# GpSimd's start in a three-layer interaction tower: the order of 78 gathers and of the first loads

## What was changed

The indices of block 1 are loaded before the rows of block 0 are saved, instead of after. `x3` and the first unit of `xroll` for tile 1 are loaded between the early and the late part of tile 0's `xbc`, and the other three units behind it in the order 1, 3, 2 instead of 3, 1, 2. Of block 1's gathers, 31 come ahead of layer 0 of tile 1, 4 within layer 0 of tile 2, and 4 behind it.

```diff
+            load_ids(1)
             save_rows(0)
-            load_ids(1)
             sp.wait_ge(xT_saved, XT_SAVES * 16)
             load_x3(0, 0)
             for k in (0, 3, 1, 2):
                 load_unit0(0, 0, k)
             load_early(0, 0)
+            load_x3(0, 1)
+            refill_units0(0, 0, 0, (0,))
             load_late(0, 0)
-            load_x3(0, 1)
-            refill_units0(0, 0, 0, (0, 3, 1, 2))
+            refill_units0(0, 0, 0, (1, 3, 2))
             sp.wait_ge(w_lo_ready, 3)
             load_early(0, 1)
             load_x3(0, 2)
...
-            BLOCK1 = (14, 26)
+            BLOCK1 = (31, 35)
             pool.wait_ge(idx_in, 16)
             gather(range(FIELDS))
             pool.wait_ge(transposed, XT_HALVES)
             pool.wait_ge(idx_in, 32)
             gather(range(BLOCK1[0]))
             layer0(0, 1)
```

## The program it belongs to

```python
e = jnp.stack([tbl_0[ids[:, 0]], tbl_1[ids[:, 1]], ...], axis=1)      # 2048 x 39 x 16
x0 = xk = e
for idx, (W, b) in enumerate(params):                                 # 128 outputs each
    z = jnp.einsum('bhd,bkd,hks->bsd', x0, xk, W) + b[None, :, None]
    z = jax.nn.relu(z)
    if idx != n_layers - 1:
        half = z.shape[1] // 2
        xk = z[:, :half, :]
        direct.append(z[:, half:, :])
    else:
        direct.append(z)
logit = jnp.sum(jnp.concatenate(direct, axis=1), axis=-1)             # sum over the 16
h = jnp.concatenate([logit, dense_ctx], axis=1)
h = jnp.maximum(h @ W_top1 + b_top1, 0.0)
h = jnp.maximum(h @ W_top2 + b_top2, 0.0)
y = h @ W_top3
```

## Baseline

| what | value |
|---|---|
| time, median of 3 (lowest to highest) | 2602.71 us (2600.61 to 2603.34) |
| the profiled execution | 2603.77 us, span 2602.0 us |
| PE busy | 2462.4 us, 95% |
| DVE busy | 2210.3 us, 85% |
| ACT busy | 1099.5 us, 42% |
| POOL busy | 1747.1 us, 67% |
| DMA | 513.26 MB, mean 197 GB/s |
| PE busy tenths, 40 slices of 65 us | 0568899999999999999999999999999999999999 |
| granted PE clock, same slices | 9889899999999999999999999999999999999999 |
| gathers, L448 | x624, mean 953 ns |
| PE busy from 300 us to 400 us | 98.79 us |

### One profiled run, no edit

The page is one execution under the profiler, slowest core; times in us unless marked ns, Lnnn a source line. Parts: engine busy times, 40 slices in busy tenths (PEclk is TensorE's granted clock), DMA queues, the critical chain, the costliest instruction groups (busy, mean ns, idle before and its releaser), DMA issues.

```text
span 2602.0 us, 27653 instructions
## 1 busy us (share of the span) xinstructions
PE 2462.4 (95%) x7872; PEld 1478.6 (57%) x7872; DVE 2210.3 (85%) x1873; ACT 1099.5 (42%) x1284; POOL 1747.1 (67%) x1262
## 2 busy tenths in 40 slices
PE   0568899999999999999999999999999999999999
PEld 0335466666666666666666666666666665666643
DVE  1467799999999999999999989999999999999950
ACT  0233344444444444444444444444444444444422
POOL 5467678677867778676767867676767877645210
PEclk9889899999999999999999999999999999999999
DMA  7847477778866687877766887777667887667310
GB/s 207 240 132 220 133 234 207 213 191 223 229 206 199 199 239 193 211 207 236 202 212 201 208 228 201 214 203 242 202 189 212 214 218 214 215 206 219 122 49 0
DMA packets 302381, 513.26 MB, mean 197 GB/s; under 512 B 31481, under 2 KB 67182, under 8 KB 302348
## 3 DMA queue, kind: packets, MB, share of 16 engines
q1 hardware_dynamic: 281420, 505.77, 66.4%
q0 software_dynamic: 20928, 7.12, 2.8%
HBM read 489.05 MB, written 32.06 MB: 200 GB/s over the span
## 4 chain that ended last, share of the span: by engine, by line
PE 79%; POOL 10%; issue 4%; DMA 2%; DVE 2%; SPq 1%; ACT 1%; ACTq 0%; POOLq 0%; DVEq 0%
PE z L858 39%; PE z L825 12%; PE z L827 11%; PE z L826 11%; POOL emb L448 6%; POOL sprod L481 2%; PE z L881 2%; POOL p_lo L488 2%; DMA xroll<-x_transposed 1%; DVE p_lo L741 1%; PE z L955 1%; ACT p_hi L606 1%; SPq L313 1%; PE tp L819 1%; PE z L943 0%
## 5 line engine op out<-in xcount | busy, mean ns | idle before, releaser
L858 PE MATMUL z<-prod,w 128*128 128x512 f32 x2816 | 1307.6, 594 | 0.0
L606 ACT ACTIVATE p_hi<-sprod 128x1024 fp32r<-128x1024 f32 x576 | 588.3, 1021 | 865.7 <-DVE sprod L734 857.6
L825 PE MATMUL z<-p_hi,w_hi 128*128 128x512 f32 (+1 forms) x1536 | 854.8, 556 | 79.1 <-DVE p_lo L741 41.4
L734 DVE TENSOR_TENSOR prod<-z,xbc 128x1024 f32<-128x1024 f32 x704 | 849.8, 1215 | 0.0
L741 DVE TENSOR_TENSOR p_lo<-sprod,p_hi 128x1024 fp32r<-128x1024 f32 x576 | 705.6, 1225 | 140.7 <-ACT p_hi L606 136.4
L858 PEld LDWEIGHTS z<-prod,w 128*128 128x128 f32 x2816 | 535.2, 190 | 451.2 <-issue 401.1
L734 DVE TENSOR_TENSOR sprod<-z,xbc 128x1024 f32<-128x1024 f32 x576 | 709.9, 1233 | 90.3 <-ACT z L573 59.7
L488 POOL TENSOR_TENSOR p_lo<-sprod,p_hi 120x1024 fp32r<-120x1024 f32 x189 | 450.0, 2381 | 440.1 <-ACT p_hi L589 439.3
L448 POOL DMA_INDIRECT emb<-tbl,idx x624 | 594.9, 953 | 204.5 <-issue 174.8
L827 PE MATMUL z<-p_hi,w_lo 128*128 128x512 f32 (+1 forms) x1536 | 610.4, 397 | 0.0
L826 PE MATMUL z<-p_lo,w_hi 128*128 128x512 f32 (+1 forms) x1536 | 609.0, 396 | 0.0
(11 more groups left out here) (52 smaller groups left out, 326.9 us busy)
## 6 DMA issues: line engine op xcount, KB each, us to landing
xbc<-x_transposed SPq DMA_DIRECT2D x192, 768.0 KB, 10.8
xroll<-x_transposed SPq DMA_DIRECT2D x192, 512.0 KB, 10.8
xbc<-x_transposed SPq DMA_DIRECT2D x192, 512.0 KB, 10.4
xbc<-x_transposed SPq DMA_DIRECT2D x64, 1024.0 KB, 8.1
x_transposed<-xT SPq DMA_DIRECT2D x64, 312.0 KB
xroll<-x_transposed SPq DMA_DIRECT2D x64, 256.0 KB, 12.9
xbc<-x_transposed SPq DMA_DIRECT2D x64, 256.0 KB, 11.8
x<-x_transposed SPq DMA_DIRECT2D x192, 80.0 KB
```

The lines of the kernel that those rows point to most:

```text
L606: nc.scalar.activation(p_hi[:, u.buf, :, :], sprod[:, :, :], ACT.Copy).then_inc(hi_ready, 1)
L734: nc.vector.tensor_tensor(out[:, 0:n, :], xk[:, :].unsqueeze(1).to_broadcast([P, n, COLS]), xbc[:, b, c:c + n, :], ALU.mult).then_inc(read ...
L825: nc.tensor.matmul(out, w_hi, hi, start=start, stop=False)
L858: last = nc.tensor.matmul(z[:, :], w[n][:, ch - SPLIT_CHUNKS[n], :], prod[:, u.buf, j, :], start=start, stop=stop)
```

## Expected

TensorE is busy all the time from about 300 us, so only prologue losses can be won: about 18 us of waits, less 1 to 3 us lost to competition, net about 17; 2602.7 - 17 = 2585.7, predicted 2586 us (2579 to 2595).

## On the chip

The edit saved 0.78% of the run time.

The changed kernel takes 2580.88 us, median of 4 runs (2580.33 to 2583.95), against 2601.81 us (2600.61 to 2603.34) for the kernel before in 4 runs: 20.9 us less. The ratio is 0.9922, with a 95% interval from 0.9904 to 0.9939. The forecast was 2586 us, within 2579 to 2595.

A forecast was written before the change was run, and what follows sets the result against it.

The forecast's parts named there:

- Only the prologue could be won: Whole program: TensorE is busy all the time from about 300 us, so only what the prologue loses can be won.
- About 18 of VectorE's 19.7 us come back: First step: moving 8 and 9 gathers away returns about 18 of the 19.7 us VectorE idles behind ScalarE.
- the 21.2 us by which GpSimd would be early: First step: gathers removed ahead of ScalarE's two waits save 10.0 and 21.2 us in sum, against waits of 10.09 and 23.0.
- The gathers fit where GpSimd was idle: GpSimd before layer 0 of tile 1: 31 gathers run from near 57 to near 97 us; layer 0 starts near 98.
- The contrary case: Gathers while SyncE fills queues: at twice their cost, 31 end near 135 us, time near 2611 us; slower given 0.03.
- Little of the earlier start is kept: Layer 0 of tile 1 starts 9 us earlier, little kept, since tile 2's layer 0 waits for a 13.84 us load.
- One to three microseconds lost to the gathers' competition with the loads: Prologue loads: the extra gathers compete with the queued loads, estimated 1 to 3 us lost.
- The forecast of 17 us: Whole kernel: net gain of about 17 us, later steps moving along unchanged, 2602.7 to 2585.7 us.

## Looking back

### Why the prediction came out right, and where its terms were off

**The main cause.** In the kernel before, ScalarE read two products of GpSimd's layer 0 in the first step (TensorE's stretch from its first product for layer 2 to the transposes of block 1) only after GpSimd had issued 12 and 13 gathers of 1.25 us each ahead of them. It waited 10.09 and 12.92 us, VectorE idled 8.44 and 11.27 us for ScalarE's results, and TensorE 17.5 us for VectorE's and GpSimd's. Moving 8 and 9 of these gathers to a place where GpSimd had stood idle took the waits down to 0.22 and 0.39 us and TensorE's step from 58.8 to 38.0 us. With the split of the gathers changed alone the kernel took 2581.73 us, 20.6 us less than before; with the early indices and the new order of the loads alone, 2599.74 us, 2.6 us less. The whole change gives 20.9 us. With eight gathers put back ahead of the first of the two products the changed kernel took 6.4 us more, and with nine put back ahead of the second 9.8 us more. So the gathers' place is the cause of nearly all of it, shown by both halves of the change and by both waits.

**Only the prologue could be won: right.** From the end of the first step on, all of the program came about 22.5 us earlier in the trace, and behind it only 0.2 us were won or lost: 22.5 us earlier at the end of the step, 22.6 us at the late transposes (2218.4 against 2241.0 us), 22.4 us in the spans. It is not always so exact: with the gathers moved alone the end of the step came 19.7 us earlier and the late transposes 21.1 us, and these 1.4 us were not traced.

**About 18 of VectorE's 19.7 us come back: too small.** The forecast set the 21.2 us by which GpSimd would be early against ScalarE's own waits, 23.0 us in sum, and left about 2 us over. That was the wrong column. ScalarE waits 2.56 us for VectorE before many of its units anyway, so a part of its wait for GpSimd delays nobody: each of its two waits was 1.65 us longer than VectorE's idle time behind it. What the waits delayed was VectorE, 8.44 + 11.27 = 19.7 us, and 21.2 us cover that in full. What remained of the two waits was 0.6 us, and VectorE shows no idle time behind them. Of its 19.7 us, 19.45 us reached TensorE: from the start of the step to its first matmul behind the second wait it took 48.79 us before and 29.34 us after.

**The clock of TensorE was left out: about 1.3 us.** In the step TensorE's idle time fell by 17.5 us and its busy time by 3.2 us, and the granted clock of the stretch rose from 0.87 to 0.96. The 3.2 us are not all a gain. Where TensorE is ahead of its producers, slower matmuls only fill time in which it would wait. With the early indices and the new order of the loads alone, TensorE was busy 3.2 us longer in the step than in the kernel before (44.45 against 41.21 us for 120 instructions, at a clock of 0.81 against 0.87), and yet the step was only 0.3 us longer (59.05 against 58.75 us). What counts is the end of the step: from TensorE's first matmul behind the second wait to the transposes it has no idle time in either kernel. Busy times of that stretch, before and then after (the stretch, its length, busy us and number of instructions of TensorE, its weight loads, VectorE, ScalarE and GpSimd, granted clock, DMA share, GB/s):

```profile
183.57:193.37 9.80, 9.80 (x24) 5.51 (x25) 8.02 (x7) 3.05 (x5) 2.65 (x2) 0.82 0.62 153
```

```profile
162.37:170.88 8.51, 8.51 (x26) 4.48 (x24) 7.59 (x7) 4.30 (x6) 1.24 (x1) 1.00 0.57 151
```

It takes 1.3 us less at a clock of 1.00 instead of 0.82. The chain of waits of the changed kernel, behind an idle time of 5.58 us at the start of the step (start us, us, what), shows how matmuls of one shape run at either of the clock's two levels, 1.2 and 2.4 GHz:

```profile
134.22 0.43 PE z L828
134.65 0.43 PE z L826
135.07 0.43 PE z L827
135.50 0.43 PE z L828
135.93 1.75 PE z L859 x4
138.14 0.24 PE z L828
138.61 0.23 PE z L827
```

The Trainium skill says in "TensorE: Matmul & The Clock Gate", section "What's actually happening", that the clock is throttled by default and that activity releases it. The traces agree in this: from 160 to 180 and from 180 to 200 us the granted clock was 0.92 and 0.82 before, with TensorE busy for 11.00 and 16.43 of 20 us, and 1.00 in both after, with TensorE busy all the time. The length of the idle time alone does not tell which level follows: a first product behind 3.74 us of idle time took 0.50 us in the kernel before, at a granted clock of 1.00 from 140 to 160 us, and one behind 3.10 us took 0.79 us in the run with eight gathers put back ahead of the first product.

**The gathers fit where GpSimd was idle: right.** The forecast had 31 gathers from 57 to 97 us and layer 0 of tile 1 at 98 us; it was 57.4 to 98.9 us, and 99.8 us. The contrary case, gathers at twice their cost beside the loads, did not come about: 31 of them took 41.5 us, 1.34 us each, of which 1.25 us is the undisturbed distance of two.

**Little of the earlier start is kept: right in kind.** Layer 0 of tile 1 started 7.2 us earlier, and the first step 1.75 us earlier, since layer 0 of tile 2 still waited for its load (127.28 us against 129.03 us before).

**One to three microseconds lost to the gathers' competition with the loads: hardly seen.** The first product of layer 1, which waits for tile 0's `xbc`, started at 97.00 instead of 95.46 us, 1.5 us later. But with the loads moved and only 14 gathers ahead it was 97.16 us, and with the gathers moved and the loads in their old order 96.21 us, so at most about 0.8 us of it is the gathers' own. The first step on TensorE began at 135.4 us with the gathers alone, at 134.8 us before, and at 133.0 us with the whole change.

**The sum, as it came out.** 19.45 us of waits that no longer reached TensorE, 1.3 us of clock at the end of the step, and 1.75 us for the earlier start of the step make 22.5 us; the spans differ by 22.4 us and the medians by 20.9 us. (The profiled execution of the kernel before, 2603.77 us, was slower than each of its four timed ones, that of the changed kernel was not.) The forecast of 17 us had 18 us for the waits, nothing for the clock, next to nothing for the earlier start, and subtracted a loss that did not show. All four made the gain too small: the time lay within the range, but 5 us below its forecast of 2586 us.

**What stays open.** The early indices and the order of the loads were not parted from each other. Together they bring 2.6 us alone (the ratio's interval reaches 1.0), and 0.9 us on top of the gathers by the medians, or 0.3 us if each is taken against the kernel before of its own runs (1.5 us at the late transposes of the traces), which the runs don't separate from nothing.

### What to carry to other kernels

Where an engine reads from two producers in one fixed order, work put ahead of one producer's product also holds the other producer; look for slow issues (here gathers of 1.25 us each) in front of a product that such a reader waits for, and move them to where their engine idles, even if nothing else moves. Price the gain by the idle time of the engine behind the reader (here VectorE's 19.7 us), not by the reader's own wait (23.0 us). A rise of TensorE's clock adds only what it saves where TensorE does not wait for its producers: 1.3 us here, of 3.2 us less busy time. A long idle time ahead of a load, here GpSimd's 21.80 us, is the place for such work.

### What the runs showed of the hardware

With eight gathers put back ahead of the first product, TensorE was idle once for 3.10 us in a step of 45.8 us. Its matmuls took 4.8 us more than in the changed kernel: 1.45 us of that lie ahead of the idle time (133.83 to 148.78 us against 133.03 to 146.53 us for the same matmuls), about 3.4 us behind it. With nine gathers put back ahead of the second product it was idle once for 7.91 us, and its matmuls took 3.0 us more in the step, at a clock of 0.88, of which 1.05 us lie ahead of it. In the kernel before, 3.74 us of idle time were followed by matmuls at full clock. So a longer idle time did not cost more clock than a short one.

A gather of 128 rows keeps GpSimd for 0.95 us, and the next one starts 1.25 us after it. Beside loads that kept the DMA engines 0.92 busy (80 to 100 us) this hardly changed: of the last 15 of the 31 gathers one took 1.96 us and the others 0.94 or 0.95 us; of all 31 four took 1.35 to 1.96 us.
